# Attention and expert layer on one core: whole-pair slots, maxima ten pairs ahead, three stack buffers

### What does this kernel compute?

```python
# x: 32 batches x 256 tokens x 128; 16 heads of 8
xl, xg = _layer_norm(x, ln_l), _layer_norm(x, ln_g)
local = zeros_like(xl)
local[:, 0:32] = _mha(xl[:, 0:32], xl[:, 0:32], local weights)   # per batch, first 32 tokens
glb = _mha(xg, xg, global weights)                              # per batch, all 256 tokens
x = layernorm(x + local + glb)
# mixture of 8 experts, one per token, capacity 1024 = 8192 / 8
tokens = x.reshape(-1, 128); gates = softmax(tokens @ Wg); idx = argmax(gates)
locations = cumsum(one_hot(idx)) - 1                # place in the expert's queue; beyond capacity: dropped
out = gate * (relu(tokens @ W1[e] + b1[e]) @ W2[e] + b2[e])
x = layernorm(x + out)
```

### Which lines change?

A slot is now one head pair: both score halves, then one filler for the slot. Maxima run LEAD = 10 head pairs ahead of the exponentials instead of 8. qs and ks have three buffers, each loaded whole; in odd steps the next stack load is the first issue, in even steps it stands behind the second maxima rows. The stack stores come last in odd steps. The transposed output and the transposed rows are copied together, logits come from that copy and precede the output product. Counting uses bf16 and gives the queue's base in fewer operations. The bias is added to the residual a step later, and the residual is added to the product a step earlier. The loop has U + 3 steps instead of U + 4.

```diff
+LEAD = 10
-    qs = sb("qs", [P, 2, NH // 2, S], BF16)
-    ks = sb("ks", [P, 2, NH // 2, S], BF16)
+    qs = sb("qs", [P, 3, NH // 2, S], BF16)
+    ks = sb("ks", [P, 3, NH // 2, S], BF16)
...
         def step(u):                                   # SyncE
             p = first_pair(u)
-            if there(u + 1):
-                load_stack(u + 1, 1)
-            if u % 2 == 0 and u >= 2 and u // 2 + 1 < NPAIR:
-                store_stacks(u // 2 + 1)
+            if u % 2 == 1 and there(u + 2):
+                load_stack(u + 2)
             if there(u):
                 place_max(u, 1)
-                load_xr(u)
+            if u % 2 == 0 and there(u + 2):
+                load_stack(u + 2)
             if routes(u - 3):
                 store_o1(u - 3)
+            if there(u):
+                load_xr(u)
             if there(u - 2) and is_local(u - 2):
                 store_y(u - 2)
+            if there(u + 1):
+                place_max(u + 1, 0)
             if p is not None and p + 2 < NPAIR:
                 load_x(p + 2)
-            if there(u + 2):
-                load_stack(u + 2, 0)
-            if there(u + 1):
-                place_max(u + 1, 0)
+            if u % 2 == 1 and (u + 1) // 2 + 1 < NPAIR:
+                store_stacks((u + 1) // 2 + 1)
...
         def score_half(u, hp, e):                      # TensorE
+            n = 8 * u + hp + LEAD
             for t in range(2):
                 if there(u):
                     exp_pass(u, hp, 1 - e, t)
-                if there(u + 1):
-                    max_pass(u + 1, hp, e, t)
+                if there(n // 8):
+                    max_pass(n // 8, n % 8, e, t)
...
+            nc.tensor.matmul(ps_m[:, 0:2 * E], c["tri_bf"][:], mask[...], start=True, stop=False)
+            nc.tensor.matmul(ps_m[:, E:2 * E], c["ones_bf"][:], mask[:, 0], start=False, stop=True)
+            nc.tensor.matmul(ps_m[:, 2 * E:3 * E], c["ones_bf"][:], mask[:, 0], start=True, stop=False)
+            nc.tensor.matmul(ps_m[:, 2 * E:3 * E], c["ones_bf"][:], mask[:, 1], start=False, stop=True)
...
+        def fill(u, hp):   # one per slot
+            # 0: p_v(u-1, 3, 0), turn_max(u, 1)          1: p_v(u-1, 3, 1), turn_x, count_tokens(u-3)
+            # 2: project v, turn_o(u-1)                  3: p_v(u, 0, 0), turn_max(u+1, 0), project q 0
+            # 4: p_v(u, 0, 1), turn_oN(u-1), turn_x1(u-2), project q 1
+            # 5: p_v(u, 1, 0), logits(u-2), project(u-1) 6: p_v(u, 1, 1), p_v(u, 2, 0)
+            # 7: p_v(u, 2, 1), project k
...
-        for u in range(U + 4):
+        for u in range(U + 3):
             for hp in range(8):
-                for e in range(2):
-                    score_half(u, hp, e)
-                    fill(u, hp, e)
+                score_half(u, hp, 0)
+                score_half(u, hp, 1)
+                fill(u, hp)
...
         def step(u):                                   # GpSimd: the new order
             if routes(u - 2):
                 deviation(u - 2)
                 norm_rows(u - 2)
             if there(u + 1):
                 split_max(u + 1, 0)
+            if there(u - 1):
+                bias_residual(u - 1)
             if routes(u - 3):
                 queue_places(u - 3)
-            if there(u):
-                bias_residual(u)
             if first is not None and first + 1 < NPAIR:
                 input_deviation(first + 1)
                 normalize_input(first + 1)
             if second is not None:
                 third_part(second)
+            if there(u + 1):
+                split_max(u + 1, 1)
+            if routes(u - 3):
+                scatter(u - 3)
```

More of the change, by code:

```diff
@@ L228, in layer @@
     stack_stored = [sem("stack_stored0"), sem("stack_stored1")]
-    stack_loaded = [[sem(f"stack_loaded{b}{f}") for f in range(2)] for b in range(2)]
+    stack_loaded = [sem(f"stack_loaded{b}") for b in range(3)]
     xr_loaded = [sem("xr_loaded0"), sem("xr_loaded1")]
@@ L333, in place_mask, with load_stack @@
             sp.wait_ge(mask_cast, 2)
[L334 to L344 removed]
+            for e in range(2):
+                for dst, src in ((qs, block_qb), (ks, block_kb)):
+                    at = HALF * e + MASKROW
+                    sp.dma_start(dst[at:at + NBLK].rearrange("p b g n -> p (b g) n"),
+                                 src[:].unsqueeze(1).to_broadcast([NBLK, 3 * NH // 2, S])).then_inc(mask_placed, 16)
+        def load_stack(u):
+            b, h, p = u % 3, u % 2, u // 2
+            wait(sp, scores, 8 * (u - 2))
             sp.wait_ge(stack_stored[p % 2], 96 * (p // 2 + 1))
[L346 removed]
+            if u < 3:
                 sp.wait_ge(stacks_cleared, 2)
[L348 removed]
+            if LU <= u < LU + 3:
                 for e in range(2):
                     at = HALF * e + MASKROW
[L352 to L353 removed]
+                    sp.dma_start(qs[at:at + NBLK, b],
+                                 nomask[:].to_broadcast([NBLK, NH // 2, S])).then_inc(stack_loaded[b], 16)
             for dst, stack in ((qs, q_stack), (ks, k_stack)):
[L355 to L356 removed]
+                src = stack[p, :, :, h * S:(h + 1) * S].rearrange("(g e d) t n -> e (d t) g n", e=2, d=DH)
                 for e in range(2):
[L358 to L359 removed]
+                    sp.dma_start(dst[HALF * e:HALF * e + STACK, b], src[e]).then_inc(stack_loaded[b], 16)
         def load_xr(u):
@@ L383, in place_max @@
                 at = HALF * e + MAXROW
[L384 removed]
+                sp.dma_start(qs[at:at + 3, u % 3, 4 * half:4 * half + 4, :],
                              mT[12 * e:12 * e + 12, half, :]).then_inc(max_rows[half], 16)
@@ L612, in count_tokens @@
             pe.wait_ge(mask_ready, batch(u) + 1)
[L613 to L634, removed]
+            nc.tensor.matmul(ps_m[:, 0:2 * E], c["tri_bf"][:], mask[:].rearrange("p t e -> p (t e)"), start=True, stop=False)
+            nc.tensor.matmul(ps_m[:, E:2 * E], c["ones_bf"][:], mask[:, 0], start=False, stop=True)
+            nc.tensor.matmul(ps_m[:, 2 * E:3 * E], c["ones_bf"][:], mask[:, 0], start=True, stop=False)
+            nc.tensor.matmul(ps_m[:, 2 * E:3 * E], c["ones_bf"][:], mask[:, 1], start=False, stop=True).then_inc(counted, 1)
+        def fill(u, hp):
+            first, second = first_pair(u), second_pair(u)
+            if hp == 0:
+                if there(u - 1):
+                    p_v(u - 1, 3, 0)
                 if there(u):
+                    pe.wait_ge(mT_ready, 2 * u + 1)
                     wait(pe, y_ready, u - 1)
@@ L638, in fill @@
                         pe.wait_ge(logits_read, batch(u - 3) + 1)
-                    if u == 0:
-                        pe.wait_ge(bo_ready, 1)
                     turn_max(u, 1)
-            if at == (1, 1):
-                project_inputs(u, 1)
-            if at == (3, 0) and routes(u - 3):
-                if there(u):
[L646 to L657, removed]
+            if hp == 1:
+                if there(u - 1):
+                    p_v(u - 1, 3, 1)
+                if first is not None:
+                    turn_x(first, 0)
+                    turn_x(first, 1)
+                if routes(u - 3):
+                    if there(u):
+                        pe.wait_ge(mT_ready, 2 * u + 2)
+                    else:
+                        pe.wait_ge(y_ready, min(u - 1, U))
+                    count_tokens(u - 3)
+            if hp == 2:
+                if second is not None:
+                    project_in(second, "v", 0)
+                    project_in(second, "v", 1)
+                if there(u - 1):
+                    if routes(u - 3):
+                        pe.wait_ge(counts_copied, batch(u - 3) + 1)
+                    else:
+                        pe.wait_ge(mT_ready, 2 * u + 2)
+                    turn_o(u - 1)
+            if hp == 3:
+                if there(u):
+                    p_v(u, 0, 0)
                 if there(u + 1):
@@ L663, in fill @@
                     turn_max(u + 1, 0)
-            if at == (5, 1):
-                project_inputs(u, 3)
+                if first is not None:
+                    project_in(first, "q", 0)
+            if hp == 4:
+                if there(u):
+                    p_v(u, 0, 1)
+                if there(u + 1):
+                    pe.wait_ge(mT_ready, 2 * u + 3)
+                elif not there(u - 1) and routes(u - 3):
+                    pe.wait_ge(counts_copied, batch(u - 3) + 1)
                 if there(u - 1):
-                    if there(u + 1):
-                        pe.wait_ge(mT_ready, 2 * u + 3)
                     turn_oN(u - 1)
[L670 to L678, removed]
+                if routes(u - 2):
+                    turn_x1(u - 2)
+                if first is not None:
+                    project_in(first, "q", 1)
+            if hp == 5:
+                if there(u):
+                    p_v(u, 1, 0)
                 if routes(u - 2):
@@ L682, in fill @@
                     project(u - 1)
```

(167 more changed lines are left out.)

115 lines of the change are left out of this document (47 added, 68 removed).

### What did one profiled run look like?

The page is one execution under the profiler, slowest core; times in us unless marked ns, Lnnn a source line. Parts: engine busy times, 40 slices in busy tenths (PEclk is TensorE's granted clock), DMA queues, the critical chain, the costliest instruction groups (busy, mean ns, idle before and its releaser), DMA issues.

```text
span 795.4 us, 19345 instructions
## 1 busy us (share of the span) xinstructions
PE 695.3 (87%) x6502; PEld 351.7 (44%) x6502; DVE 572.3 (72%) x1714; ACT 489.4 (62%) x883; POOL 490.7 (62%) x1004
## 2 busy tenths in 40 slices
PE   1579779898999999899999999999999729999991
PEld 1334333343444444344444444444433415777771
DVE  5555577685888989789888888888887311666664
ACT  1335456585777878678787778787877505344340
POOL 3232324556687877777777768775756650666666
PEclk9755898997999999999999999999999858999996
DMA  4632576756254353352543434525431110343321
GB/s 114 173 107 61 160 193 149 200 137 188 77 166 156 97 174 108 120 176 73 178 145 105 160 104 145 163 70 161 147 95 45 36 57 23 101 132 96 97 73 36
DMA packets 145778, 95.36 MB, mean 120 GB/s; under 512 B 14404, under 2 KB 137885, under 8 KB 145680
## 3 DMA queue, kind: packets, MB, share of 16 engines
q1 hardware_dynamic: 139824, 85.35, 37.0%
q0 software_dynamic: 4096, 7.81, 2.9%
q10 hardware_dynamic: 1760, 0.96, 0.6%
HBM read 47.70 MB, written 45.74 MB: 117 GB/s over the span
## 4 chain that ended last, share of the span: by engine, by line
PE 65%; SPq 13%; DMA 6%; issue 5%; POOL 4%; DVE 4%; ACT 3%; POOLq 0%; ACTq 0%; DVEq 0%
PE ps_b L536 16%; PE ps_o L562 15%; SPq L329 6%; PE ps_a L1382 6%; PE ps_b L1376 5%; SPq L358 4%; DMA qs<-mT 4%; PE ps_f L477 3%; PE ps_f L482 3%; PE ps_f L472 2%; SPq L384 2%; DVE mx L942 2%; POOL out L1496 2%; PE ps_m L572 2%; PE ps_m L606 2%
## 5 line engine op out<-in xcount | busy, mean ns | idle before, releaser
L942 DVE TENSOR_REDUCE mx<-ps_a 128x2 f32<-128x512 f32 (+1 forms) x576 | 374.7, 657 | 109.6 <-PE ps_a L513 102.5
L760 ACT ACTIVATE prob<-ps_b 128x1024 f32<-128x1024 f32 (+1 forms) x288 | 280.7, 975 | 102.5 <-PE ps_b L536 95.0
L536 PE MATMUL ps_b<-qs,ks 59*128 59x256 bf16 (+1 forms) x1152 | 223.3, 276 | 25.7 <-DMA qs<-mT 22.9
L513 PE MATMUL ps_a<-ks,qs 56*128 56x256 bf16 (+1 forms) x1152 | 223.3, 278 | 7.9 <-DVE mx L942 5.0
L562 PE MATMUL ps_o<-prob,vp 128*32 128x256 f32 (+1 forms) x2304 | 183.7, 393 | 0.0
L536 PEld LDWEIGHTS ps_b<-qs,ks 59*128 59x128 bf16 x1152 | 67.0, 95 | 186.2 <-issue 112.2
L1236 POOL DMA_INDIRECT routed<-row,slot x64 | 67.2, 1051 | 31.9 <-issue 26.6
L1496 POOL DMA_INDIRECT out<-res,dest x64 | 64.6, 1010 | 34.2 <-DVE res L1471 19.1
L1172 POOL CAST mpart<-mx 128x16 bf16<-128x16 f32 x72 | 14.0, 194 | 115.2 <-DVE mx L942 114.7
L562 PEld LDWEIGHTS ps_o<-prob,vp 128*32 128x32 f32 x2304 | 46.8, 111 | 61.1 <-issue 54.1
L513 PEld LDWEIGHTS ps_a<-ks,qs 56*128 56x128 bf16 x1152 | 65.2, 96 | 13.4 <-DVE mx L942 8.9
(11 more groups left out here) (125 smaller groups left out, 1047.8 us busy)
## 6 DMA issues: line engine op xcount, KB each, us to landing
qs<-q_stack SPq DMA_DIRECT2D x144, 96.0 KB
ks<-k_stack SPq DMA_DIRECT2D x144, 96.0 KB
q_stack<-part SPq DMA_DIRECT2D x18, 384.0 KB, 3.0
k_stack<-part SPq DMA_DIRECT2D x18, 384.0 KB, 3.5
q_stack<-part SPq DMA_DIRECT2D x18, 256.0 KB, 3.1
k_stack<-part SPq DMA_DIRECT2D x18, 256.0 KB, 3.6
routed<-empty SPq DMA_DIRECT2D x8, 520.0 KB, 5.7
rows_sb<-routed SPq DMA_DIRECT2D x16, 260.0 KB, 3.8
```

Source lines behind the costliest of these rows:

```text
L513: ins = nc.tensor.matmul(ps_a[:, e, qt * S:qt * S + keys.stop - keys.start], qs[half, h, hp, qt * P:(qt + 1) * P], ks[half, h, hp, keys], ...
L536: ins = nc.tensor.matmul(ps_b[:, exp_bank(hp, e), kt * n:(kt + 1) * n], ks[half, u % 2, hp, kt * P:(kt + 1) * P], qs[half, u % 2, hp, quer ...
L760: nc.scalar.activation(prob[:, hp, 0:2 * n].rearrange("p (a n) -> p a n", a=2), src, ACT.Exp).then_inc(exp_done, 1)
L942: nc.vector.reduce_max(mx[:, u % 2, :, col], ps_a[:, e].rearrange("p (t k) -> p t k", t=2)[:, :, 0:k], axis=AX).then_inc(max_done, 1)
```

### What were the times without the change?

| what | value |
|---|---|
| time, median of 3 (range) | 801.28 us (797.48 to 801.32) |
| profiled execution: its time, its span | 797.34 us, 795.4 us |
| TensorE matmul busy | 695.3 us (87%) |
| VectorE busy | 572.3 us (72%) |
| ScalarE busy | 489.4 us (62%) |
| GpSimd busy | 490.7 us (62%) |
| chain that ended last | PE 65%, SPq 13%, DMA 6%, issue 5% |
| mean granted clock of TensorE | 0.925 |

### Did it help?

New time over old: 0.951, so faster.

The kernel took 763.15 us (median of 4, 759.5 to 764.15) against 801.3 us before (median of 4, 797.48 to 806.5): ratio 0.951, 95% interval 0.945 to 0.957, so about 38 us faster. Ratios are formed from runs in the chip's faster state alone, so they need not equal the quotients of the medians. The profiled execution took 764.15 us, the longest of the four, with a span of 762.4 us; before, it took 797.34 us, less than any of the four runs, with a span of 795.4 us.

The account below looks back on a forecast made before the run. TensorE was taken to bound the long middle, 120 to 560 us. Terms 12 + 6 + 8 + 6 + 4 - 3 = 33 us, a quarter to a third given back, left 25 us less: 776 us, range 757 to 797.

Parts of the forecast that it names:

- TensorE's waits bound the middle: From 120 to 560 us TensorE is busy 420.5 of 440 us, so gain must come from its waits, slow clock or work.
- The rows' wait goes and the logits' wait goes: From 120 to 560 us, 12.1 us of waits for maxima's rows nearly go; 5.7 us ahead of the logits go.
- The terms of 12 us for the stalls and 8 us for the slow clock: From 120 to 560 us: 12 us from eight stalls for maxima's rows, about 8 us from the missing 0.02 of clock.
- Counting (6 us) and logits (6 us) as savings that add: bf16 counting saves an estimated 0.2 us in each of 32 steps, 6 us; an earlier single copy saves the logits' wait, 6 us.
- A quarter to a third of 33 us given back: Of the 33 us summed, a quarter to a third is lost to new waits, leaving 25 us less.
- larger lumps of filler work: With whole slots fillers come in larger lumps, while VectorE, ScalarE and GpSimd have little slack per slot.
- Drain and prologue: The 28 us drain loses one of four steps, perhaps 4 us; two more head pairs before the first exponential cost about 3.
- The strongest way to the other side: At slot 3 TensorE may wait about a microsecond for GpSimd in each of 32 steps, ending near 812 us; slower 0.13.

### Why was the prediction right or wrong?

The main cause of the gain: in even steps SyncE's in-order queue no longer holds the second half of the maxima's rows, which the exponentials of the same step need beside the queries in qs, behind the stack load and the stack stores. Before, the rows lay copied and unissued for 3.98 us on average in steps 4, 6 and 8 and for 1.71 us in the even steps from 10 to 30; after, for 0.03 us. TensorE's waits for these rows fell from 22.9 to 3.4 us, and with them went stretches at the lower clock (0.89 to 0.98 in steps 4 to 8).

Four runs frame it. With stores and load put back ahead of the rows, and everything else of the change kept, the kernel took 793.8 us against 798.2 us before, and these waits were 39.7 us; but there the load also waited for the stores of its own step to land, which the old order did not ask for, and of the 29.7 us by which its span was longer than that of the changed kernel, 21.4 lay in steps 4 to 8 and only 4.4 in steps 9 to 31. With the stores alone put back ahead of the rows it took 767.0 us, so with three buffers and the load out of the way the stores cost little. With only the stores moved to the end of the odd steps in the old kernel it took 789.9 us against 794.7 us before: by its profiled execution that gave 9.5 of the 12.6 us in steps 9 to 31, and nothing in steps 4 to 8 (96.9 us against 93.6). With the rows put first in the old kernel of two buffers it took 870.1 us, since nearly every step then waited for its stack (54.2 us). So the order brings most of the gain. In steps 4 to 8 it is mainly the place of the load (85.5 us in the changed kernel with the stores alone ahead of the rows, 79.4 with neither); from step 9 on, in the old kernel, mainly that of the stores. How these parts add up there is not settled, since the full order put back cost less in steps 9 to 31 than moving the stores had gained. The freedom to put the load behind the rows comes with loads that are issued well before they are needed; whether the third buffer alone gives it is not shown, as no run has the third buffer without whole loads and the longer lead.

**TensorE's waits bound the middle (right).** The forecast took the gain from its waits, its slow clock and its work, and 27 of the 33 us between the two profiled spans came from steps 4 to 31, most of it in even steps that had stalled.

**The rows' wait goes and the logits' wait goes (right, with part of the reason missing).** 22.9 to 3.4 us and 7.9 to 1.3 us over the execution. The forecast named the waits, but gave the lead, the number of issues and the stores' place as the reasons; that the load stood ahead of the rows was not among them, and in steps 4 to 8 this was the larger part. With stores and load put back ahead of the rows, the load waited 3.7 us in the queue for the stores to land, and the rows behind it waited along. The Trainium skill says, in "DMA: Bandwidth & Descriptors", section "Anatomy of one DMA — SWDGE (gpsimd) path", that DMA engines do not wait on semaphores and that any semaphore wait happens on the issuing sequencer before dispatch; this trace agrees.

**The terms of 12 us for the stalls and 8 us for the slow clock (about right where they were read, but the stretch was cut too short).** They were read from 120 to 560 us, which is nearly steps 5 to 31. Those steps became 22.9 us shorter (440.9 to 418.0), of which about 5 us is shorter undisturbed steps (0.13 us in 14 odd ones, some 0.25 us in 13 even ones), so some 18 us is stalls with their slow clock, against 20 forecast. The sum had nothing for the steps ahead of that stretch: step 4 gave 3.9 us (20.5 to 16.6), and the local steps 0 to 3 gave 5.1 us (62.2 to 57.1, clock 0.71 to 0.79), 9 us that were left out. The gain of the local steps lies in step 1, which ran at a granted clock of 0.56 before and 1.00 after. Why the clock rose earlier was not tried; the old kernel with only the stores moved had most of it too (step 1 in 11.4 us instead of 16.8).

**Counting (6 us) and logits (6 us) as savings that add (this is the step that failed).** The forecast counted both as they stand; that other waits grow it allowed for only as a lump. Both savings are real: counting went from 0.55 to 0.18 us a step, more than forecast, and the logits' wait of 0.23 us went, 0.6 us together. Yet an undisturbed odd step went only from 15.81 to 15.68 us and an even one from about 15.5 to 15.25, about 5 us over steps 5 to 31 where the two terms held 12 us over 32 steps. The waits for VectorE's maxima (5.0 to 10.8 us) and for oT, the transposed output's copy (1.0 to 5.7 us), grew by 10.5 us, on average 0.29 us in each of 36 steps, which is most of what is missing: VectorE is now busy 318 of 355 us in steps 9 to 31, where it was busy 318 of 368. What else holds a step at 15.25 us was not tried.

**A quarter to a third of 33 us given back (about right in size, but made up for by chance).** The terms of the sum gave about 24 us (18 for the stalls and the clock, 5 for counting and logits, 3.8 behind step 31, less 2.7 for the prologue), so about 9 us of 33 was given back. The 9 us that the sum left out made up for it: that the two profiled spans differ by just 33 us is chance, and the medians differ by 38 because the profiled execution of the kernel before was shorter than its median. The reason given, larger lumps of filler work, holds only in part. Whole slots do wait more for maxima. But with the product with V put between the two halves of a slot, that wait fell to 3.8 us and the time rose to 781.0 us, with 26.7 us of waits for exponentials. Two losses the forecast did not name: 11.1 us more of waits for stacks, most of them ahead of step 4, and 2.3 us in step 5, where the load still goes ahead of the rows and these flew for 6.33 us.

**Drain and prologue (about right).** The forecast gave 4 us to the drain for its lost step and took 3 us for two more head pairs of maxima in the prologue. Behind the last exponential 2.4 us went, and in steps 32 to 35 another 1.4 us. The prologue cost 2.7 us, but not for the two head pairs alone: its wait for stacks grew from 2.6 to 6.4 us and a wait of 2.4 us for the rows went.

**The strongest way to the other side (it did not happen, but is one pair away).** The forecast feared that TensorE would wait at slot 3 for GpSimd's split. With the lead of ten TensorE waits 0.5 us ahead of all transposes of maxima together; with a lead of nine it waited 30.6 us for that split, in 31 stalls, about the microsecond a step that was feared, and the kernel took 801.0 us against 794.7 us before.

### What carries over to other kernels?

In an in-order DMA queue, compare when the data of a small, urgent transfer are ready with when it is issued, and look at what stands ahead of it, above all whether a semaphore wait of another transfer does: a small late transfer goes first, a large early one gets buffers enough to stand behind it. Price stalls by the lengths of whole steps, which hold the slow clock too, and over all steps; a stretch that leaves out the irregular start leaves out a good part of the gain. Where two engines are nearly full, work taken from one can come back as a wait for the other.

### What did the runs show of the hardware that was not expected?

Ten issues in a row cost a small transfer more than its own flight: in step 16 before, SyncE's queue spent 7.4 us on ten issues (311.23 to 318.67 us), 0.31 to 0.87 us each but for one of 2.10 us, while the rows behind them, 6 KB a transfer, flew 1.90 us. Each issue by itself was short beside its transfer: the stack stores among them took 0.45 to 0.87 us to issue, and stack stores of this kernel landed a median 3.0 to 3.9 us after their issue. The Trainium skill says in "DMA: Bandwidth & Descriptors", section "Issuing engines are not separate DMA queues", that the time to initiate a DMA is usually small relative to the DMA itself; for single transfers this trace agrees.

The flight of the same rows varied: 1.90 us in step 16 before, 6.33 us in step 5 after, where a whole stack load and, before it, two clears of the routed table were issued ahead of them and the DMA engines were busy for 0.91 of steps 4 to 8. What part each of these had was not tried.

The kernel before scattered more than the kernel after: 797.5 to 806.5 us in four runs against 759.5 to 764.2 us. Its stalls in even steps differ between steps of the same work (15.46 to 18.74 us from step 9 on); whether that is the source of the scatter was not tried.
